# The gram of a recommendation tower: one 26 by 26 matmul per sample in place of one 128 by 104 matmul per four samples

## The diff under test

Each sample gets a matmul of its own: its 26 first columns are the weights, its columns 1 to 26 are streamed, and the 26 by 26 result goes to the partitions from 32 s on, where s is the sample's place in its four. All four results of a quad now lie in the same 26 columns of the accumulator, and what reads them is moved there. The waits, the chunks and the copies' shapes stay as they are.

```diff
@@ block_move (last group)
-            buf = ps_g[n % 2][s * ROWS:(s + 1) * ROWS, :, s * PAIR_G + j:s * PAIR_G + j + (k - 1) * PACK + 1:PACK]
+            buf = ps_g[n % 2][s * ROWS:(s + 1) * ROWS, :, j:j + (k - 1) * PACK + 1:PACK]
@@ gram_chunk
                 for k in range(CHUNK):
-                    s = (c * CHUNK + k) * PACK
-                    last = nc.tensor.matmul(ps_g[n % 2][:, k, 0:PACK * PAIR_G], featT[:, b, s:s + PACK, :],
-                                            featT[:, b, s:s + PACK, 1:FEATURES], start=True, stop=True)
+                    for s in range(PACK):
+                        sample = featT[:, b, (c * CHUNK + k) * PACK + s, :]
+                        last = nc.tensor.matmul(ps_g[n % 2][s * ROWS:s * ROWS + PAIR_G, k, 0:PAIR_G],
+                                                sample[:, 0:PAIR_G], sample[:, 1:FEATURES], start=True, stop=True)
                 last.then_inc(gram_made, 1)
@@ copy_gram
                     last = nc.scalar.activation(
-                        cols[:, s, :, :], ps_g[n % 2][s * ROWS:s * ROWS + PAIR_G, :, s * PAIR_G:(s + 1) * PAIR_G],
+                        cols[:, s, :, :], ps_g[n % 2][s * ROWS:s * ROWS + PAIR_G, :, 0:PAIR_G],
                         ACT.Copy)
```

## What the kernel has to compute

```python
e = jnp.stack([tbl_0[ids[:, 0]], ..., tbl_25[ids[:, 25]]], axis=1)        # (2048, 26, 128)
combined = jnp.concatenate([dense_features[:, None, :], e], axis=1)       # (2048, 27, 128)
interactions = jnp.einsum('bfd,bgd->bfg', combined, combined)
z = interactions[:, iu, ju]                                               # iu, ju: triu_indices(27, k=1)
h = jnp.concatenate([z, r_dense_features], axis=1)                        # (2048, 479)
h = jnp.maximum(h @ W_top1 + b_top1, 0.0)                                 # 512
h = jnp.maximum(h @ W_top2 + b_top2, 0.0)                                 # 256
y = h @ W_top3                                                            # 1
```

## Where the time went without the edit

| | |
|---|---|
| time, median of 3 runs | 453.63 us (452.62 to 453.98) |
| span of the profiled execution | 449.3 us |
| TensorE matmuls (PE) busy | 381.9 us, 85% |
| TensorE weight loads (PEld) busy | 366.7 us, 82% |
| ScalarE (ACT) busy | 263.7 us, 59% |
| VectorE (DVE) busy | 224.5 us, 50% |
| GpSimd (POOL) busy | 295.5 us, 66% |
| chain that ended last | PE 44%, POOL 21%, issue 12%, DMA 12%, ACT 8%, DVE 3% |
| mean granted TensorE clock | 0.958 |

### Its profile

The page is one execution under the profiler, slowest core; times in us unless marked ns, Lnnn a source line. Parts: engine busy times, 40 slices in busy tenths (PEclk is TensorE's granted clock), DMA queues, the critical chain, the costliest instruction groups (busy, mean ns, idle before and its releaser), DMA issues.

```text
span 449.3 us, 8343 instructions
## 1 busy us (share of the span) xinstructions
PE 381.9 (85%) x3028; PEld 366.7 (82%) x3028; DVE 224.5 (50%) x239; ACT 263.7 (59%) x492; POOL 295.5 (66%) x323
## 2 busy tenths in 40 slices
PE   1735288997999979997999799997999699987997
PEld 1635287997999979997989699997989699987876
DVE  5876404751577036732584056804663147657700
ACT  2121756676676655758576837675665747674812
POOL 5877647777777777777777777777777777770000
PEclk9968599999999969999999989999999999999999
DMA  4456302222222222221222222222222122225000
GB/s 120 163 185 206 107 26 58 60 74 56 63 61 75 59 55 63 66 61 50 64 71 63 54 59 68 58 58 58 59 71 60 49 64 68 59 57 176 0 1 1
DMA packets 23388, 31.74 MB, mean 71 GB/s; under 512 B 9514, under 2 KB 16037, under 8 KB 23370
## 3 DMA queue, kind: packets, MB, share of 16 engines
q0 software_dynamic: 9600, 19.68, 17.2%
q1 hardware_dynamic: 11786, 9.98, 7.2%
q10 hardware_dynamic: 1984, 1.84, 1.5%
HBM read 28.94 MB, written 0.01 MB: 64 GB/s over the span
## 4 chain that ended last, share of the span: by engine, by line
PE 44%; POOL 21%; issue 12%; DMA 12%; ACT 8%; DVE 3%; SPq 0%; POOLq 0%; ACTq 0%
POOL emb L380 20%; PE ps_g L421 16%; DMA gram<-in_tbl_dram 10%; PE ps_g L464 8%; PE ps_t L437 6%; ACT gram L758 6%; PE ps_m L469 3%; PE ps_m L470 3%; PE ps_m L471 3%; PE ps_m L493 3%; DVE emb L634 2%; DMA emb<-in_tbl_dram,ids_tile 2%; PE ps_t L519 1%; PE ps_m L398 1%; DVE featT L627 1%
## 5 line engine op out<-in xcount | busy, mean ns | idle before, releaser
L380 POOL DMA_INDIRECT emb<-in_tbl_dram,ids_tile x300 | 290.4, 968 | 100.0 <-issue 84.5
L619 DVE TENSOR_TENSOR onehot<-ps_m,row_id 128x2048 fp32r<-128x2048 f32 x58 | 130.8, 2286 | 46.6 <-PE ps_m L398 40.5
L758 ACT ACTIVATE gram<-ps_g 26x208 f32<-26x208 f32 x224 | 117.8, 526 | 27.7 <-PE ps_g L464 16.9
L464 PE MATMUL ps_g<-featT 128*128 128x104 f32 x1024 | 126.6, 277 | 8.1 <-ACT gram L758 3.0
L464 PEld LDWEIGHTS ps_g<-featT 128*128 128x128 f32 x1024 | 118.5, 192 | 14.0 <-ACT gram L758 7.8
L421 PE MATMUL ps_g<-onehot,table_high 125*128 125x256 f32 x448 | 115.9, 296 | 5.2 <-DVE table_low L691 4.1
L421 PE MATMUL ps_g<-onehot,table_low 125*128 125x256 f32 x448 | 111.0, 285 | 0.0
L421 PEld LDWEIGHTS ps_g<-onehot,table_high 125*128 125x128 f32 x448 | 86.8, 194 | 6.6 <-issue 5.1
L421 PEld LDWEIGHTS ps_g<-onehot,table_low 125*128 125x128 f32 x448 | 86.8, 194 | 0.0
L437 PE MATMUL ps_t<-ident,emb 128*128 128x128 f32 x300 | 49.3, 292 | 40.5 <-issue 17.2
L437 PEld LDWEIGHTS ps_t<-ident,emb 128*128 128x128 f32 x300 | 35.8, 149 | 43.1 <-issue 20.9
(11 more groups left out here) (51 smaller groups left out, 325.6 us busy)
## 6 DMA issues: line engine op xcount, KB each, us to landing
emb<-in_tbl_dram,ids_tile POOLq DMA_INDIRECT x300
gram<-in_tbl_dram SPq DMA_DIRECT2D x9, 500.0 KB
w_quads<-in_w_blocks_dram ACTq DMA_DIRECT2D x1, 1792.0 KB, 9.0
gram<-in_W_top_dram SPq DMA_DIRECT2D x3, 512.0 KB, 19.9
x<-in_dense_t_dram SPq DMA_DIRECT2D x8, 128.0 KB
x<-gram SPq DMA_DIRECT2D x15, 9.0 KB
x<-gram SPq DMA_DIRECT2D x15, 8.0 KB
x<-gram SPq DMA_DIRECT2D x15, 7.0 KB
```

The costliest lines, as they stand in the source:

```text
L380: pool.indirect_dma_start(out=emb[:, b, f, :], out_offset=None, in_=tables[GATHERED_TABLES[f]][:, :], in_offset=bass.IndirectOffsetOnAxis( ...
L464: last = nc.tensor.matmul(ps_g[n % 2][:, k, 0:PACK * PAIR_G], featT[:, b, s:s + PACK, :], featT[:, b, s:s + PACK, 1:FEATURES], start=True, ...
L619: nc.vector.tensor_tensor(onehot[:, i % ONEHOT_BUFS, :, :], ps_m[i % 2][:, 0:GCOLS].unsqueeze(1).to_broadcast([128, OH_ROWS, GCOLS]), row_ ...
L758: last = nc.scalar.activation(cols[:, s, :, :], ps_g[n % 2][s * ROWS:s * ROWS + PAIR_G, :, s * PAIR_G:(s + 1) * PAIR_G], ACT.Copy)
```

## Measured

Slower: a run takes 0.85% more time than it did.

| | before | after |
|---|---|---|
| time, median of 14 runs | 453.04 us | 457.54 us |
| ratio after to before | | 1.0085 (95% interval 1.0059 to 1.0111) |
| span of the profiled execution | 449.3 us | 456.4 us |
| mean granted TensorE clock | 0.958 | 0.828 |
| end of the last gather | 405.1 us | 405.5 us |

The kernel became slower by 0.85%, about 3.9 us. The two profiled spans differ by more, 7.1 us. A part of that is spread between executions: in all executions for which both are known, the time is 1.9 to 2.0 us above the span, so the profiled one of the kernel before took about 451.3 us, which is 1.7 us less than the median. The gathers end at the same time; all of the difference lies behind them.

A forecast was written before the change was run, and what follows sets the result against it. TensorE's small pairs were to outlast ScalarE's copies in the gram: 17 us from six groups plus 12 from the first and last make 29, less 5 for overlap, giving 477 us, range 452 to 528.

The forecast's parts named there:

- TensorE becoming slower than ScalarE's copies: In the gram: a chunk takes TensorE 2.9 us against 2.19 for ScalarE's copies, 6 us more a group.
- the price of a pair: Gram, weight load plus matmul of 26 columns: 0.045 us, between 0.023 if scaled by columns and 0.11 if not.
- overlap: In the gram: the four column groups overlap part of their work, for which 5 us were taken off the 29.
- The upper end of the prediction's range: In the gram: at 0.06 us a pair a chunk takes 3.8 us, and the time is near 530 us.
- The rival that was named: In the gram: pairs at 0.03 us or less, ScalarE's copies set the pace, 452 to 454 us; no separate chance given.
- The slack: TensorE's wait for gathered rows: in six groups it absorbs some 3.2 us of the 6 each, leaving 17 us.
- the last group: Nothing absorbs the loss in the first and the last group, which together add 12 us.

## Looking back

### Why the prediction was wrong, although its direction held

The kernel became slower by 0.85% (about 3.9 us); the prediction was 477 us, 24 us slower than before. That it named the right direction was luck: the reason it gave, TensorE becoming slower than ScalarE's copies, did not come about.

**The failed step: the price of a pair.** The prediction put a pair of weight load and matmul with 26 columns at 0.045 us, a chunk of 64 pairs at 2.9 us, and from this TensorE as the slower partner of ScalarE, 6 us a group of two tiles. Measured were 0.014 us a pair at the half clock and 0.0085 at the full one; a chunk whose pairs followed each other without gaps took 0.7 to 1.1 us where ScalarE's copy of one takes about 2.1. The estimate added a fixed cost to a price scaled by columns, and took off only 5 us for overlap. With all four samples sent to one column group instead, a pair cost 0.027 us, so the overlap of four groups is a factor of three. The Trainium skill, page "TensorE: Matmul & The Clock Gate", section "Measured speedup vs the span model", gives 2.38 times for three column groups at 512 streamed columns; the 3.2 times for four groups at 26 columns here is in line with it. Its section "Back-to-back issue gap" states a floor of about 25 ns for a matmul of 1 to 64 columns; the kernel with one column group, 27 ns, agrees with it, the one with four, 8.5 ns, does not, and the measurement decides. The upper end of the prediction's range was also added up low: with 0.06 us a pair its own terms give about 540 us, where it says near 530.

**The rival that was named, and missed the time all the same.** The prediction gave as the strongest other way a pair of 0.03 us or less, with ScalarE's copies setting the pace as before and a time of 452 to 454 us. Its condition came true. Its first consequence came true in the number only: a half of the gram, the four chunks of one tile, lasts 8.3 us where it lasted 8.4. With the copies alone setting the pace it could be about 6.5 us, as it was in one half whose first copy started after 1.05 us and which lasted 6.6 us. In most others the saving went into gaps that the trace explains by no other engine, which in one of them made the first copy start 2.95 us into the half instead of 2.06. The Trainium skill, page "TensorEngine Tiling (Array Packing)", section "PSUM Bottleneck", warns that after such a gain the copies out of PSUM may become the bottleneck, and the trace agrees as far as TensorE's waits for ScalarE in the gram rose from 3.0 to 15.6 us. But the time was 457.5 us. Missing, in the rival as in the prediction, was the clock.

**The main cause.** Around each half of the gram there is now a stretch in which TensorE is granted 1.2 GHz instead of 2.4, and it reaches into the products, transposes and layers behind. The mean granted clock fell from 0.958 to 0.828. 194 weight loads of 128 columns outside the gram came 0.21 us apart instead of 0.118 (37 before), 15 us more than before and about 20 with the transposes counted, while the gram itself gained 1. That this lost clock is what cost the time is shown by a run of the changed kernel with fourteen full-size matmuls more in each half, at the places of its two waits for a copy, whose result nobody reads: clock 0.939, 40 slow loads, and 454.1 us, ratio 0.998 to the kernel before (interval 0.995 to 1.001), with the small matmuls all kept. Conversely, the kernel before with three quarters of the matmuls of chunks 2 to 4 left out fell to a clock of 0.849 and was not faster (1.0026, 0.9997 to 1.0056).

**What brings the clock down.** In short, TensorE has too little to do inside the half, and the waits for copies are only a part of it. They alone do lower the clock: with full-size matmuls and waits of 1.3 and 1.0 us it was 0.897, with waits of 1.7 and 1.4 us 0.849. But the changed kernel came to 0.828 with waits of only 0.9 and 1.0 us, and in five of its 16 stretches at half clock the fall came inside a half before any wait for a copy in it, once with 70 small pairs and gaps of 0.41 and 0.35 us as all that TensorE had done there. Small pairs without the waits, all four samples in one column group, kept the clock at 0.932. So the waits and the small pairs with their gaps both go into it; how much each, no run separates.

**The slack.** The prediction let about 3 us a group vanish in the wait for gathered rows. This held: GpSimd's gathers ended at 405.5 us against 405.1, and TensorE's idle time before the transposes of the gathered rows fell by 14.0 us, from 40.5 to 26.5. About what was left came out at the end: 7 us in the trace, which is set against a fast execution of the kernel before, and 4 in the ratio of the runs. Also the last group came out as the place where nothing absorbs it: 50.9 us from the last gather to the end instead of 44.2, and 45.7 with the extra matmuls.

**What stays open.** The gaps for which the trace names nobody, up to 1.0 us each and 14.1 us in all, are not what cost the 4 us by themselves, for with 11.3 us of them left the time was back. Whether they come from the delivery of instructions, and how the fall of the clock divides between them, the size of the pairs and the waits, stays open.

### What to carry to other kernels

An engine made faster where another one sets the pace gains nothing, and TensorE can lose by it: what it saves here turned into gaps and short waits, and the stages next to them ran at half the clock. Before cutting TensorE work inside a loop paced by copies out of the accumulators, read the clock row of the page and ask what TensorE will do in the time won; a cut may pay if the copies get shorter too, or if useful matmuls of another stage are moved into the gap, but neither was tried by itself. And a price for a matmul shape that no row shows deserves either a direct measurement or a forecast centred on both of its bounds.

### What the runs showed of the hardware

- Pairs of weight load and matmul of 26 columns, spread over four column groups, follow each other every 0.0085 us at the full clock and 0.014 at the half clock; in one column group every 0.027 us.
- With small matmuls and two waits of about 1 us in a half of 8.3 us, the mean clock fell from 0.958 to 0.828, and in five of 16 falls no wait for a copy had yet come in that half. With full-size matmuls around waits of 1.0 to 1.3 us it fell to 0.897 and 0.923, and with waits of 1.7 and 1.4 us to 0.849.
- Four copies of 26 by 208 by ScalarE took 1.58 us when all read partitions 0 to 25, each starting about 0.36 us after the one before, and 2.12 us when each read another group of 32 partitions, 0.53 us apart.
- Among the 52 runs of the kernel before that were made beside the experiments, the 11 with a mean clock under 0.9445 had a median of 456.8 us and the 18 with one above 0.9555 a median of 452.85: the same kernel spreads by 4 us with its clock. That is a correlation only.
